# An attention stage between two expert layers: router work of each batch moved by steps, row scatters paced

## Chip, cores and metric

The kernel runs on one core of one Trainium2 chip. The metric is the device time of one execution in microseconds (us), lower is better. Engines are named as in the profile: PE (TensorE matmul), PEld (its weight loads), DVE (VectorE), ACT (ScalarE), POOL (GpSimd), SP (SyncE, which only issues transfers here).

## What is computed

The reference is a "macaron" block over x of 4 x 512 rows by 256: half an expert layer, attention, half an expert layer, each on a layer norm and each with a residual.

```python
x = x + 0.5 * ffn(layernorm(x), ...)   # router: top 4 of 16 experts, softmax gates
x = x + attn(layernorm(x), Wqkv, bqkv, Wo, bo)   # 16 heads of 16, causal, ALiBi slopes
x = x + 0.5 * ffn(layernorm(x), ...)
# ffn: logits = t @ gate_w.T + gate_b; vals, idx = top_k(logits, 4); gates = softmax(vals)
#      y = experts' MLP of the rows routed to them; delta = sum of gates * y
```

The routing is done by scattering each row, four times, into one region per expert in memory (`x_rows`), running the experts over tiles of 128 rows, and gathering back.

## The kernel before

Three stages follow one another in one program on all engines: `moe(0)`, `middle()` and `moe(1)`. Only `middle()` is changed. It combines the first expert layer, does the attention, and makes the router's work for the second expert layer.

The attention runs in 16 periods n (0 to 15). Four periods make a batch, and each handles four heads. A period has eight steps k (0 to 7). In every step the engines do, in the order in which the loops are written (each engine takes its instructions in that order):

- PE: `score_k` of period n (transposed scores, to be exponentiated), two `score_q` of period n+2 (scores used only for the row maximum; none in periods 14 and 15), and the side work of the step. After step 7 come the first half of `weigh` (probabilities times v), its second half in step 1 of the next period, `turn_max` in step 2 and `spread_sums` of period n-2 (inverse sums spread over rows).
- DVE: two `take_max` for the two `score_q` (line 1603, four widths), and its side work: `divide` of period n-2 after `spread_sums`, `invert` in step 6.
- ACT: one `exp`, and its side work.

`score_q(j)` waits for `take_max(j-2)`: two PSUM banks take turns. So PE stalls whenever DVE is more than two products late. `score_k(k)` waits for `exp(k-2)`.

The side work, placed by small tables (`z_turn`, `qk_piece`, `v_piece`, `out_piece`, `u_turn`) and by `batch(n, r, back_by)`, which names a batch when n % 4 is r. For a batch b whose attention has ended, it is: `project_out` in four pieces (PE, line 1277) and `add_out` (DVE, line 1640) give x; `moments`, `variance` (DVE), `root_of` (ACT), `normalise`, `centre` (DVE, lines 1647 to 1676) give u; `turn_u` (PE, line 1288), `row_hi`, `uT_out` (ACT), `row_lo` (DVE, line 1683); `make_gates` (PE, line 1297), `logits_out` (1690), `choose` (1698 to 1702), `spread_choice` (1707, 1708), `mark` (1714 to 1724) on DVE; `rank` (PE, 1306 to 1313), `locate` (DVE, 1731 to 1738), which makes the row numbers `row_to`; `exps` (ACT), `gates_out` (DVE). For the next batches there are the layer norm before attention (`moments_p`, `variance_p`, `norm_p`), `z_turn`, four `make_qk` in periods 4 and 8, two `make_v` in periods 5 and 9, and `combine` (DVE, line 1545) in step 3 of periods 0, 1, 4 and 5.

In the kernel before, the batch that ended with period 4b+3 has its `project_out` pieces at (period mod 4, step) = (1,6), (2,0), (2,3), (2,5), its norm at (2,6) to (3,2), `turn_u` at (3,3) and (3,5), `make_gates` at (3,7), `choose` to `mark` at (0,0) to (0,2), and `rank` and `locate` at (1,0). For batch 2 the last part stands behind period 15. Then comes the tail: batch 3 goes through all of this in one chain, up to its row numbers, its scatters and the loads of the second expert layer.

POOL issues 64 row scatters, four for each tile i of 128 rows (`scatter`, line 1124). Tile i follows in program order after period i+9's other POOL work, and waits only for its rows and for its batch's `row_to`. PSUM banks 6 and 7 are shared by all side work in the order of `seats`; each user waits until the user before has freed the bank.

## Time and profile before

| | us |
|---|---|
| Median of 3 runs | 1008.7 (1004.68, 1009.16, 1008.7) |
| Profiled execution | 1004.68, its span 1003.0 |
| Middle's periods 4 to 15 (from the end of the first half of period 3's `weigh`) | 489.4 to 687.7 |
| Tail: end of period 15 to the second expert layer's first matmuls | 687.7 to 743 |

Times are microseconds from the start of the span unless marked ns. A period's window here goes from the end of the first half of `weigh` of the period before to the end of its own; for period 15 it runs to the end of both halves. PEclk is the mean granted clock of TensorE as a share of 2.4 GHz: 1.00 is 2.4 GHz throughout, 0.50 is 1.2 GHz throughout. The rows by window have these columns: the window, its length, busy time and count of PE, PEld, DVE, ACT and POOL, then PEclk, the busy share of the DMA engines, and GB/s. A timeline's row is start, length, engine, line, operation, names and shapes, count, and in brackets the idle time before it and who ended it.

### The profile page before, as it was taken

To read this page: it belongs to the slowest core of one execution; us is meant where nothing else is said; L and a number is where in the kernel's file an instruction comes from. 1 tells how busy PE (TensorE), PEld (TensorE's weight loads), DVE (VectorE), ACT (ScalarE), POOL (GpSimd) and SP (SyncE) were. 2 spreads that over 40 slices of the span, in tenths; PEclk is the share of its full clock that TensorE was granted. 3 is DMA by queue.
4 is the path that set the end of the run, shared out by engine and by line. 5 is a ranking of instruction groups with operands and counts; after the bars stand their busy time and mean duration, and the time that the engine had idled before them with its cause. 6 is when DMAs were issued, how large, how long until landed. Compare 5 with 4: busy or idle time off the path is not lost.

```text
span 1003.0 us, 22336 instructions
## 1 busy us (share of the span) xinstructions
PE 742.1 (74%) x5722; PEld 442.0 (44%) x5722; DVE 613.6 (61%) x1961; ACT 444.7 (44%) x974; POOL 330.7 (33%) x356
## 2 busy tenths in 40 slices
PE   2222199998999926877888999887239999999930
PEld 2222066555656613233344454345226666666620
DVE  6898065555655556577677667737515566665547
ACT  2534055554555524244546544441125555555510
POOL 3777623333333313201001160233623333333320
PEclk9999999999999976687999898898569999999975
DMA  9773535544444343622120143244343333333348
GB/s 307 273 252 142 179 82 164 169 155 154 146 130 137 84 130 123 205 74 70 52 69 19 56 148 112 86 140 172 138 132 93 92 93 96 96 92 93 76 142 277
DMA packets 120111, 131.63 MB, mean 131 GB/s; under 512 B 39596, under 2 KB 101525, under 8 KB 119864
## 3 DMA queue, kind: packets, MB, share of 16 engines
q1 hardware_dynamic: 101656, 91.11, 30.5%
q0 software_dynamic: 13728, 34.64, 9.6%
q10 hardware_dynamic: 4608, 4.46, 1.3%
q8 instruction: 55, 0.90, 0.4%
q14 instruction: 64, 0.52, 0.2%
HBM read 69.54 MB, written 64.21 MB: 133 GB/s over the span
## 4 chain that ended last, share of the span: by engine, by line
PE 44%; SPq 14%; DVE 14%; issue 12%; POOL 6%; DMA 5%; ACT 2%; ACTq 2%; DVEq 0%; POOLq 0%
PE banks L406 12%; POOL x_rows L332 6%; PE banks L428 6%; PE banks L1232 4%; SPq L218 3%; PE banks L1187 3%; SPq L231 3%; SPq L217 3%; SPq L229 3%; PE banks L1277 3%; DVE pbh L1603 2%; DVE X L726 2%; PE banks L415 2%; PE banks L388 2%; PE banks L1164 2%
## 5 line engine op out<-in xcount | busy, mean ns | idle before, releaser
L340 POOL DMA_INDIRECT y_rows<-y,goal x158 | 155.7, 985 | 313.9 <-ACT y L498 300.7
L406 PE MATMUL banks<-w1s,rT 128*128 x948 | 232.0, 381 | 0.0
L688 DVE TENSOR_SCALAR pbh<-banks 128x256 f32<-128x256 f32 x158 | 67.1, 424 | 197.5 <-ACT pbh L484 197.5
L1603 DVE CUSTOM_DVE_ANT_0 pbh<-banks,maskq 128x128 bf16<-128x128 f32 (+3 forms) x256 | 115.5, 488 | 58.1 <-PE banks L1187 50.5
L1438 ACT ACTIVATE w2s<-banks 128x1024 f32<-128x1024 f32 (+3 forms) x128 | 88.1, 700 | 117.0 <-PE banks L1218 114.7
L406 PEld LDWEIGHTS banks<-w1s,rT 128*128 128x128 f16 x948 | 93.1, 98 | 95.8 <-issue 2.4
L428 PE MATMUL banks<-w2s,hsT 128*128 x948 | 129.2, 273 | 0.0
L484 ACT ACTIVATE pbh<-banks 128x256 f32<-128x256 f32 x158 | 60.5, 383 | 122.2 <-PE banks L406 122.2
L477 ACT ACTIVATE rT<-banks 128x512 f16<-128x512 f16 x158 | 93.6, 593 | 38.1 <-PE banks L388 37.6
L491 ACT ACTIVATE hsT<-pbh 128x256 f16<-128x256 f32 x158 | 65.8, 416 | 71.1 <-DVE pbh L696 71.0
L1187 PE MATMUL banks<-arena 63*128 63x128 f16 (+3 forms) x256 | 71.5, 328 | 33.8 <-DVE mx L1603 33.0
L428 PEld LDWEIGHTS banks<-w2s,hsT 128*128 128x128 f16 x948 | 92.1, 98 | 8.9
L388 PE MATMUL banks<-ident,row 128*128 128x128 f16 x632 | 62.2, 222 | 45.6 <-DMA goal<-x_rows 45.2
L1124 POOL DMA_INDIRECT x_rows<-row,row_to x64 | 61.8, 966 | 97.4 <-DVE row_to L1736 79.1
L388 PEld LDWEIGHTS banks<-ident,row 128*128 128x128 f16 x632 | 47.4, 98 | 86.8 <-DMA goal<-x_rows 54.8
L332 POOL DMA_INDIRECT x_rows<-row,row_to x64 | 70.5, 1102 | 34.1 <-issue 19.2
L703 DVE TENSOR_TENSOR hsT<-pbh,hsT 128x256 f16<-128x256 f32 x158 | 67.2, 425 | 22.9 <-ACT hsT L491 1.0
L696 DVE SCALAR_TENSOR_TENSOR pbh<-pbh 128x256 f32<-128x256 f32 x158 | 67.2, 425 | 5.4
L415 PE MATMUL banks<-ident,hsT 128*128 128x128 f16 x632 | 61.0, 219 | 11.2 <-issue 7.6
L710 DVE COPY hsT<-banks 128x512 f16<-128x512 f16 x158 | 66.0, 418 | 4.0 <-PE banks L415 3.8
L498 ACT ACTIVATE y<-banks 128x256 f32<-128x256 f32 x158 | 58.1, 368 | 8.5 <-PE banks L428 8.2
L402 PE MATMUL banks<-bias,pick 128*128 128x512 f16 x158 | 60.4, 383 | 0.0
(238 smaller groups left out, 1068.0 us busy)
## 6 DMA issues: line engine op xcount, KB each, us to landing
row<-x_rows SPq DMA_DIRECT2D x158, 128.0 KB
arena<-in_w SPq DMA_DIRECT2D x16, 512.0 KB, 6.4
w1s<-y_rows SPq DMA_DIRECT2D x16, 512.0 KB, 4.8
arena<-y_rows SPq DMA_DIRECT2D x16, 512.0 KB, 7.9
qk_split<-w1s SPq DMA_DIRECT2D x48, 128.0 KB
arena<-qk_split SPq DMA_DIRECT2D x64, 96.0 KB, 2.3
w_lent<-w1s SPq DMA_DIRECT2D x22, 256.0 KB
w1s<-w_lent SPq DMA_DIRECT2D x11, 512.0 KB, 4.4
```

The lines of the kernel that those rows point to most:

```text
L332: pool.indirect_dma_start(x_rows[m], bass.IndirectOffsetOnAxis(ap=row_to[:, i, k:k + 1], axis=0), row[:, i % NR, :], None).then_inc(scatte ...
L340: pool.indirect_dma_start(y_rows[m], bass.IndirectOffsetOnAxis(ap=goal[:, c, :], axis=0), y[:, n % NY, :], None, bounds_check=K * T - 1, o ...
L388: mm = pe.transpose(bank16[n % 2][:, q * P:(q + 1) * P], rows[:, c, q * P:(q + 1) * P], ident16[:, :])
L406: mm = pe.matmul(o, rT[:, n % 2, 2 * r + k, :], w1s[:, bass.ds(e, 1), k, w, :], start=False, stop=(k == HC - 1 and w == 1))
L415: mm = pe.transpose(bank16[4 + n % 2][:, q * P:(q + 1) * P], hs[:, n % 2, q, :], ident16[:, :])
L428: mm = pe.matmul(o, hT[:, n % 2, 2 * r + k, :], w2s[:, bass.ds(e, 1), k, w, :], start=False, stop=(k == 1 and w == 1))
L477: act.activation(rT[:, n % 2], bank16[n % 2][:, 0:512].rearrange("p (q n) -> p q n", q=4), ACT.Copy).then_inc(each("rT"), 1)
L696: dve.scalar_tensor_tensor(h[:, n % 2, :], p[:, n % 2, :], GELU_LIMIT, b[:, n % 2, :], ALU.min, ALU.mult).then_inc(each("h"), 1)
L703: dve.tensor_tensor(hs[:, n % 2, 2:4, :], h[:, n % 2, :].rearrange("p (k n) -> p k n", k=2), hs[:, n % 2, 0:2, :], ALU.subtract).then_inc( ...
L1187: pe.matmul(bank[j % 2][:, 0:(i + 1) * P], stacks[0][at:at + HALF - 1, pair, i * P:(i + 1) * P], stacks[1][at:at + HALF - 1, pair, 0:(i + ...
L1438: act.activation(probs[j][:, 2 * pl:2 * pl + 2, :], banks[:, first:first + 2, 0:SEQ - j * P], ACT.Exp, scale=0.25).then_inc(s("exp"), 1)
L1603: dve.tensor_tensor_reduce(junk[:, (n * U + j) % 3, 0:W], bank[j % 2][:, 0:W], maskq[:, SEQ - W:], 1.0, -3e38, ALU.add, ALU.max, mx[:, n % ...
```

## The change

- `project_out` pieces move to (1,4), (1,6), (1,7), (2,0); `turn_u` to (2,5), (2,7); the norm of the batch to (2,1) to (2,4); `make_gates` to (3,3), `choose` to `mark` to (3,4) to (3,6), `rank` to (3,7), `locate` to (0,0) of the following period. `row_lo` goes to (2,6) and (3,0), `exps` to (3,5), `gates_out` to (0,2).
- `spread_sums` moves from step 4 to step 1, `divide` from step 4 to the head of step 2.
- On DVE, `divide`, `add_out`, `locate` and `logits_out` stand at the head of a step, ahead of its two `take_max`; an `add_out` stands in the step after its `project_out`.
- Batch 2's `choose`, `spread_choice`, `mark` and `rank` go from behind period 15 into it; `locate(2)` comes directly behind it.
- `scatter` of tiles 0 to 7 goes into periods 8 to 15, one tile in each, with each of the four issues waiting for two more `score_k` steps. Tiles 8 to 11 wait for four points of the tail; tiles 12 to 15 are as before.

No instruction is added or taken away except waits. `seats` is changed to match and is left out below.

```diff
             def out_piece(n, k):
-                t = {(1, 6): 0, (2, 0): 1, (2, 3): 2, (2, 5): 3}.get((n % 4, k))
+                t = {(1, 4): 0, (1, 6): 1, (1, 7): 2, (2, 0): 3}.get((n % 4, k))
             def u_turn(n, k):
-                pair = {(3, 3): 0, (3, 5): 1}.get((n % 4, k))
+                pair = {(2, 5): 0, (2, 7): 1}.get((n % 4, k))
...
+                def scatter(i, paced):
+                    b = i // TPB
                     pool.wait_ge(route("row_hi"), NT + i + 1)
-                    pool.wait_ge(route("row_to"), B + i // TPB + 1)
+                    pool.wait_ge(route("row_to"), B + b + 1)
                     for k in range(K):
+                        if paced:
+                            pool.wait_ge(s("scores_k"), (b + 2) * QG * KS + i % TPB * KS + 2 * k + 2)
...
-                    if n >= 9:
-                        scatter(n - 9)
-                for i in range(PERIODS - 9, NT):
-                    scatter(i)
+                    if 2 * QG <= n < NU:
+                        scatter(n - 2 * QG, True)
+                scatter(8, False)
+                pool.wait_ge(s("o_copied"), NU)
+                scatter(9, False)
+                pool.wait_ge(s("oT"), NU)
+                scatter(10, False)
+                pool.wait_ge(s("x"), NT)
+                scatter(11, False)
+                for i in range(12, NT):
+                    scatter(i, False)
...
-                        if k == 0 and batch(n, 1, -2) is not None:
-                            rank(batch(n, 1, -2))
+                        if k == 7 and batch(n, 3, -1) is not None:
+                            rank(batch(n, 3, -1))
-                        if k == 4 and n >= 2:
+                        if k == 1 and n >= 2:
                             spread_sums(n - 2)
-                        if k == 7 and batch(n, 3, -1) is not None:
+                        if k == 3 and batch(n, 3, -1) is not None:
                             make_gates(batch(n, 3, -1))
...
                 for n in range(NU):
                     for k in range(KS):
+                        if k == 2 and n >= 2:
+                            divide(n - 2)
+                        piece = out_piece(n, k - 1) if k else out_piece(n - 1, KS - 1)
+                        if piece:
+                            add_out(*piece)
+                        if k == 0 and batch(n, 0, -2) is not None:
+                            locate(batch(n, 0, -2))
+                        if k == 4 and batch(n, 3, -1) is not None:
+                            logits_out(batch(n, 3, -1))
...
                         b = batch(n, 2, -1)
                         if b is not None:
-                            if k == 6:
+                            if k == 1:
                                 dve.wait_ge(s("x"), b * TPB + TPB)
                                 moments(b)
-                            if k == 7:
+                            if k == 2:
                                 variance(b)
+                            if k == 4:
+                                normalise(b)
+                                centre(b)
+                            if k == 6:
+                                row_lo(b, 0)
+                                row_lo(b, 1)
...
                             if k == 0:
+                                row_lo(b, 2)
+                                row_lo(b, 3)
+                            if k == 4:
                                 choose(b)
-                            if k == 1:
+                            if k == 5:
                                 spread_choice(b)
-                            if k == 2:
+                            if k == 6:
                                 mark(b)
```

What this does to the order of the engines, at three places. In these lists `ISA pbh,mx<-banks,maskq` is a `take_max` and `BN_STATS` is `moments`.

DVE, before, period 10 step 6 to period 11 step 1 (batch 1's norm): two `take_max` stand between `moments` and `variance`, and four more follow before the first `normalise` instruction.

```order
L1647 BN_STATS stats<-X 128x6 x4
L1603 ISA pbh,mx<-banks,maskq 128x384
L1603 ISA mx 128x1
L1603 ISA pbh,mx<-banks,maskq 128x512
L1603 ISA mx 128x1
L1652 BN_AGGR mv<-stats 128x2 x4
L1655 TENSOR_SCALAR shifted<-mv 128x4
L1656 TENSOR_SCALAR shifted<-mv 128x4
```

DVE, after, period 10 steps 4 and 5: `normalise` and `centre` follow one another with no `take_max` between.

```order
L1671 TENSOR_TENSOR newton<-root 128x8
L1672 TENSOR_TENSOR newton<-newton,shifted 128x8
L1673 TENSOR_SCALAR newton<-newton 128x8
L1674 TENSOR_TENSOR norm<-root,newton 128x8
L1675 TENSOR_SCALAR scale<-norm 128x4
L1676 TENSOR_SCALAR grow<-norm 128x4
L1677 SCALAR_TENSOR_TENSOR drop<-mv,norm 128x4
L1686 SCALAR_TENSOR_TENSOR y<-X,mv,normw 128x256 x4
L1613 ISA pbh,mx<-banks,maskq 128x384
```

In the kernel before, two `take_max` stood between the last `normalise` instruction (line 1667) and `centre` (line 1676).

PE, before, period 10 steps 3 and 4: a `project_out` piece (`banks<-w1s,oT`), the scores of step 4 and `spread_sums`; another piece follows in step 5.

```order
L1277 MATMUL banks<-w1s,oT 128x256 x4
L1210 MATMUL banks<-arena 128x256 x2
L1214 MATMUL banks<-later_than,row_of 128x64 x2
L1218 MATMUL banks<-later_than,row_of 128x128 x2
L1187 MATMUL banks<-arena 128x128
L1187 MATMUL banks<-arena 128x256
L1244 MATMUL banks<-oT,spread_sum 128x512
```

PE, after, the end of period 9 and the start of period 10: the pieces of steps (1,7) and (2,0) with `weigh` between. From here to `turn_u` (`banks<-ident,y`) in step 5, PE has no side work but the second half of `weigh`, `spread_sums` and `turn_max`.

```order
L1286 MATMUL banks<-w1s,oT 128x256 x4
L1241 MATMUL banks<-w2s,arena 17x512 x4
L1241 MATMUL banks<-w2s,arena 17x384 x4
L1219 MATMUL banks<-arena 128x512 x2
L1223 MATMUL banks<-later_than,row_of 128x64 x2
L1227 MATMUL banks<-later_than,row_of 128x128 x2
L1196 MATMUL banks<-arena 128x128
L1196 MATMUL banks<-arena 128x256
L1286 MATMUL banks<-w1s,oT 128x256 x4
```

PE, the end of period 15. Before: `make_gates` of batch 2 stands directly ahead of `weigh`, and its `rank` behind `spread_sums`.

```order
L1297 MATMUL banks<-gatew,hsT 128x16 x8
L1232 MATMUL banks<-w2s,arena 17x512 x4
L1232 MATMUL banks<-w2s,arena 17x384 x4
L1232 MATMUL banks<-w2s,arena 17x256 x4
L1232 MATMUL banks<-w2s,arena 17x128 x4
L1244 MATMUL banks<-oT,spread_sum 128x512
L1306 MATMUL banks<-mask,before 128x64
```

After: `make_gates` is gone four steps up, and `rank` stands ahead of `weigh`.

```order
L1315 MATMUL banks<-mask,before 128x64
L1318 MATMUL banks<-mask,ones 128x48
L1318 MATMUL banks<-mask,ones 128x32
L1318 MATMUL banks<-mask,ones 128x16
L1322 MATMUL banks<-mask,ones 128x16 x4
L1241 MATMUL banks<-w2s,arena 17x512 x4
```

## Rows read from the trace of the kernel before

**Rows 1.** The page: its first line, and one group of its part 5.

```profile
span 1003.0 us, 22336 instructions
...
L1603 DVE CUSTOM_DVE_ANT_0 pbh<-banks,maskq 128x128 bf16<-128x128 f32 (+3 forms) x256 | 115.5, 488 | 58.1 <-PE banks L1187 50.5
```

**Rows 2.** Busy time of the engines by window, one for each period 5 to 15.

```profile
507.10:524.20 17.10, 14.35 (x136) 7.59 (x137) 13.06 (x47) 6.47 (x10) 0.47 (x1) 1.00 0.22 68
524.20:540.30 16.10, 15.81 (x136) 8.53 (x132) 12.58 (x52) 9.33 (x18) 2.78 (x4) 1.00 0.07 21
540.30:558.90 18.60, 15.35 (x119) 7.55 (x123) 14.85 (x65) 9.87 (x19) 0.00 (x0) 0.86 0.16 44
558.90:576.60 17.70, 16.72 (x140) 6.13 (x134) 11.77 (x53) 11.39 (x19) 4.12 (x4) 0.95 0.19 56
576.60:591.70 15.10, 14.42 (x145) 7.76 (x146) 11.55 (x47) 6.47 (x10) 9.85 (x11) 1.00 0.49 156
591.70:607.30 15.60, 14.90 (x128) 8.05 (x128) 10.13 (x40) 6.50 (x10) 6.02 (x7) 1.00 0.27 90
607.30:623.80 16.50, 14.74 (x121) 7.22 (x125) 13.36 (x61) 9.33 (x18) 0.00 (x0) 0.85 0.38 114
623.80:639.70 15.90, 13.03 (x116) 4.96 (x110) 10.54 (x53) 6.58 (x11) 0.00 (x0) 0.84 0.22 70
639.70:657.70 18.00, 16.13 (x122) 7.59 (x118) 10.22 (x43) 6.47 (x10) 11.51 (x12) 0.72 0.58 191
657.70:671.10 13.40, 12.49 (x114) 7.25 (x112) 3.48 (x11) 6.48 (x10) 3.84 (x4) 1.00 0.19 69
671.10:687.70 16.60, 13.20 (x126) 7.65 (x122) 9.23 (x46) 8.53 (x17) 0.00 (x0) 0.79 0.22 66
```

**Rows 3.** Timeline of DVE, periods 10 to 12: start, length, engine, line, operation.

```profile
605.31 1.34 DVE L1647 BATCH_NORM_STATS2 stats<-X 128x6 f32<-128x256 f32 x4
...
607.64 0.37 DVE L1652 BATCH_NORM_AGGREGATE mv<-stats 128x2 f32<-128x6 f32 x4
...
610.02 0.16 DVE L1661 TENSOR_TENSOR newton<-root 128x8 f32<-128x8 f32 x1
...
611.72 1.67 DVE L1676 SCALAR_TENSOR_TENSOR y<-X,mv,normw 128x256 f32<-128x256 f32 x4
...
622.20 0.66 DVE L1690 SCALAR_TENSOR_TENSOR logits<-banks,norm,gateb 128x16 f32<-128x16 f32 x4 [0.41 <-PE banks L1297]
...
626.48 0.40 DVE L1698 MAX8 top<-logits 128x8 f32<-128x16 f32 x4
...
629.75 0.42 DVE L1714 TENSOR_TENSOR pbh<-pbh,kth 128x256 f32<-128x256 f32 x1
...
631.07 0.55 DVE L1603 CUSTOM_DVE_ANT_0 pbh<-banks,maskq 128x384 bf16<-128x384 f32 x1
```

**Rows 4.** Timeline of PE: side work at full clock, then `weigh` at half clock.

```profile
583.72 1.12 PE L1244 MATMUL banks<-oT,spread_sum 128*128 128x512 f32 x2
...
587.42 1.99 PE L1277 MATMUL banks<-w1s,oT 128*128 128x256 f32 x8
...
589.97 1.70 PE L1232 MATMUL banks<-w2s,arena 128*17 128x512 f32 x16
...
612.35 0.74 PE L1288 MATMUL banks<-ident,y 128*128 128x128 f32 x4
...
620.21 1.96 PE L1297 MATMUL banks<-gatew,hsT 128*128 128x16 f32 x16
622.09 3.19 PE L1232 MATMUL banks<-w2s,arena 128*17 128x512 f32 x16
```

**Rows 5.** Timeline of DVE: the cast of `spread_choice` in period 8.

```profile
564.21 1.07 DVE L1707 CAST topf<-topi 128x16 f32<-128x16 uint32 x1
```

**Rows 6.** Timelines of DVE and POOL in the tail.

```profile
691.30 0.96 DVE L1625 RECIPROCAL pbh<-banks 128x128 f32<-128x128 f32 x1
...
716.41 0.96 POOL L1124 DMA_INDIRECT x_rows<-row,row_to  x1 [4.24 <-DVE row_to L1736]
```

More of the change, by code:

```diff
@@ L1353, in tensor @@
                             turn_u(*u_turn(n, k))
-                        if k == 0 and batch(n, 1, -2) is not None:
-                            rank(batch(n, 1, -2))
+                        if k == 7 and batch(n, 3, -1) is not None:
+                            rank(batch(n, 3, -1))
                         if k == 1 and n >= 1:
@@ L1360, in tensor @@
                             turn_max(n + 1)
-                        if k == 4 and n >= 2:
+                        if k == 1 and n >= 2:
                             spread_sums(n - 2)
-                        if k == 7 and batch(n, 3, -1) is not None:
+                        if k == 3 and batch(n, 3, -1) is not None:
                             make_gates(batch(n, 3, -1))
@@ L1370, in tensor @@
                 spread_sums(NU - 2)
-                rank(B - 2)
                 spread_last()
@@ L1518, in scalar @@
                             make_z(n // 4 + 2, 2 * (k - 4) + 1)
+                        b = batch(n, 2, -1)
+                        if b is not None:
+                            if k == 3:
+                                root_of(b)
+                            if k in (5, 7):
+                                row_hi(b, k - 5)
+                                row_hi(b, k - 4)
+                            if k in (6, 7):
+                                uT_out(b, k - 6)
                         b = batch(n, 3, -1)
                         if b is not None:
-                            if k == 0:
-                                root_of(b)
-                            if k in (3, 5):
-                                row_hi(b, k - 3)
-                                row_hi(b, k - 2)
-                            if k in (4, 6):
-                                uT_out(b, (k - 4) // 2)
-                        if k == 2 and batch(n, 0, -2) is not None:
-                            exps(batch(n, 0, -2))
+                            if k == 5:
+                                exps(b)
                 act.wait_ge(route("pad_at"), 2)
@@ L1819, in vector @@
                             v_out(*v_piece(n, k))
-                        if k == 4 and n >= 2:
-                            divide(n - 2)
                         if k == 6 and n >= 1:
                             invert(n - 1)
-                        if out_piece(n, k):
-                            add_out(*out_piece(n, k))
                         b = batch(n, 2, -1)
                         if b is not None:
-                            if k == 6:
+                            if k == 1:
                                 dve.wait_ge(s("x"), b * TPB + TPB)
@@ L1837, in vector @@
-                            if k == 2:
-                                centre(b)
-                            if k in (5, 6):
-                                row_lo(b, 2 * (k - 5))
-                                row_lo(b, 2 * (k - 5) + 1)
-                            if k == 7:
-                                logits_out(b)
-                        b = batch(n, 0, -2)
-                        if b is not None:
                             if k == 0:
+                                row_lo(b, 2)
@@ L1858, in vector @@
-                choose(B - 2)
-                spread_choice(B - 2)
-                mark(B - 2)
+                        if k == 2 and batch(n, 0, -2) is not None:
+                            gates_out(batch(n, 0, -2))
+                locate(B - 2)
                 divide(NU - 2)
-                locate(B - 2)
                 divide_last()
```

18 lines of the change are left out of this document (4 added, 14 removed).

## Prediction

> **What bounds the kernel now.** I read the page for the span (1003.0 us in a profiled execution of 1004.68), then the windows by period, then the timelines of DVE and PE inside them. The two expert layers are untouched, so only the middle counts. The windows [rows 2] show that no single engine bounds a period: PE is busy 12.5 to 16.7 us of 13.4 to 18.6, and DVE 3.5 to 14.9. What matters is where DVE's long pieces stand. `score_q` may run only two products ahead of `take_max`, so a long DVE piece stalls PE unless PE has side work of its own in the same step. Periods 9 and 10 show the good case: PE 14.42 of 15.1 and 14.90 of 15.6 us busy, clock 1.00. Periods 7, 11 and 12 show the bad one: PE idles 3.3, 1.8 and 2.9 us, and the granted clock falls to 0.84 to 0.86. At half clock the first half of `weigh` takes 3.19 us where it takes 1.70 at full clock [rows 4].
>
> How much of each window is slow clock can be worked out. Period 10 has 14.90 us of PE work at full clock with three `project_out` pieces of 1.99 [rows 2, 4], of which each adds about 1.95 after overlap, so a bare period is about 9.1. Period 13 is a bare period plus one piece and a small `rank`, 11.4, but shows 16.13: 4.7 us are clock. The same sum for 7, 8, 11, 12, 14 and 15 gives about 2.2, 1.7, 2.2, 3.6, 0.5 and 3. About 18 us of PE time in periods 7 to 15 is slow clock, part of it hidden in waits.
>
> **The change, part by part.** I write out periods at full clock, step by step, with the durations of rows 1, 3 and 4: two `take_max` 0.7 (narrow) or 1.2 (wide), in all 16 x 0.488 = 7.8 us [rows 1]; `moments` 1.3; `variance` 0.6 (from 607.64, three small operations); `normalise` 1.1 (from 610.02 to 611.72, less two narrow `take_max`); `centre` 1.6; `logits_out` 0.66; `choose` 1.0; `mark` 1.3 (629.75 to 631.07) [rows 3]; `add_out` 0.4 (estimate, by one `take_max` of its width); PE's pieces by rows 4; `score_k` 0.3 to 0.5 and a `score_q` pair 0.3 or 0.5 a step (estimates: eight of each, `weigh` 2.5, `spread_sums` 1.1 and `turn_max` 0.6 give the bare 9.1).
>
> *Periods 1 mod 4* (5, 9, 13) get two more `project_out`. They were PE bound or nearly so. Period 9: 15.1 + 2 x 1.95 less `rank` 0.3 = 18.8. Period 5: the 3.9 us, less 0.8 because the first piece now runs in the shadow of `combine`, where `spread_sums` (1.12) ran before: 17.1 + 3.1 = 20.2. Period 4 loses that same filler beside its `combine`: 17.7 + 1.0. Period 13: 9.1 + 3 x 1.95 + 0.3 waiting = 15.4 at full clock, where 18.0 stands now.
>
> *Periods 2 mod 4* (6, 10, 14) are the heart. Period 10, from its start: PE runs `score`s and the last piece to 2.8. DVE adds it (3.2), takes two wide maxima (4.6), `moments` (5.9), `divide` (6.7), two maxima (7.6), `variance` (8.2), two wide maxima (9.4), ACT makes the root beside them, then two maxima (10.3), `normalise` (11.5), `centre` (13.1). PE has, in steps 2 to 4, only scores and `turn_max`: it is ready with step 4's products at 9.8, then waits for `centre` at 12.3 before `turn_u` (0.74). DVE's backlog holds `score_q` of steps 6 and 7 to 14.6 and 15.6; the second `turn_u` and `weigh` (1.70) end at 18.0. Against 15.6 now: +2.4, though PE's work falls by 2.4. Period 6 has the same with the next batch's `variance_p`, `norm_p` and `zT_lo` in it, and `turn_u` of step 7 must wait for bank 7 until `zT_lo` has freed it: 20.8 against 16.1. Period 14 has no `take_max`; x, `moments`, `variance`, root, `normalise` and `centre` are one chain from 2.8 to 9.9, and `weigh` ends at 12.6 against 13.4.
>
> *Periods 3 mod 4* (7, 11, 15) lose `normalise`, `centre` and `turn_u`, and get `choose` to `mark` behind `make_gates`. Period 11: gates done at 7.9, `logits_out` 8.6, maxima, `choose` 10.5, maxima 11.8, `spread_choice` 12.4, maxima, `mark` 14.5, `rank` 14.9, `weigh` 16.6. That is 16.5 now, so nothing is gained: `rank` stands ahead of `weigh`, and the `mark` it waits for holds `weigh` up. Period 7, with a z turn at its head, 17.5 against 18.6. Period 15 has no maxima, so gates to mask takes about 4.3: gates done at 6.1, mask 10.4, both halves of `weigh` to 13.3, against 16.6.
>
> *Periods 0 mod 4* lose `choose` to `mark`, and get `locate` at their head, which hides beside `weigh`. Period 12: 13.1 written out; the same writing out of the present period 12 gives 14.1 where 15.9 stands, so I take 13.9. Period 8 is bound by four `make_qk`: 15.5 against 17.7.
>
> A rule of the skill bears on period 8. The cast of `spread_choice` took 1.07 us there [rows 5], beside a POOL subtraction, and is far longer than the other small pieces. The Trainium skill, in "SBUF — State Buffer", section "Who interferes with whom", says that DVE in a two-port mode and GpSimd exclude each other for a whole instruction. The trace agrees with it here. By this rule the cast's move is worth 0.9 us once; it lies inside the 2.2 us that period 8 gains.
>
> *The scatters.* They cost PE, DVE and ACT nothing that I find: with 10 to 12 of them in periods 9 and 13, period 9 ran at 15.1 us and clock 1.00 [rows 2]. Pacing them is worth between 0 and, if period 13's whole slow clock were theirs, 4.7; I take 0 by period 9, the nearest row. Added waits hold only the scatters queued behind them on POOL. Nobody needs those rows before the second expert layer, except that `row_hi` and `mark` reuse the row buffer eight tiles later; the last paced scatter comes with the last `score_k` of period 15, long before `row_hi` of batch 3.
>
> *The tail.* Batch 2's scatters already end 4.24 us before batch 3's row numbers [rows 6]; having them sooner shortens nothing. `divide_last` starts at 691.30; `locate(2)` in front of it goes, between 0 and 1.3 us (the price of `mark`), but `spread_sums` and its bank hold `divide_last` just as long: I take 0.3. The last 16 scatters and the pads stay.
>
> **The sum.** Periods 4 to 15 now: 17.7, 17.1, 16.1, 18.6, 17.7, 15.1, 15.6, 16.5, 15.9, 18.0, 13.4, 16.6 = 198.3. Written out for the change: 18.7, 20.2, 20.8, 17.5, 15.5, 18.8, 18.0, 16.6, 13.9, 15.4, 12.6, 13.3 = 201.3. So +3.0, less 0.3 in the tail: +2.7 at full clock throughout. But the same writing out of the present periods 5 to 15 comes to some 11 us less than measured, and that difference is slow clock not hidden by waits. If the change had as much, it would cost +13.5. PE's long idle times are in periods 6, 10 and 14 (about half idle from 6 to 16 us into the period) and in steps 4 to 7 of 7 and 11, so slow stretches will come, but some fall on stretches that wait anyway. I take half: +8. Against the profiled execution 1004.7 + 8 = 1012.7; the median of the runs lies 4.0 above it, so **1017**.
>
> The Trainium skill, "TensorE: Matmul & The Clock Gate", part 1, says that the default state is throttled and that activity releases it. It speaks against this change, which takes filler work from the periods where DVE is long. By that rule alone the sum would be the +13.5 case, 1022; without any slow clock it is +2.7, 1011. The trace agrees as far as it goes: periods 7, 11 and 12, where PE idled, have 0.84 to 0.86.
>
> **Rivals.** (a) *Clock stays up*: the written sum of +2.7, time 1007 to 1013. For it: the denser periods 5, 9 and 13 keep PE busy, and period 13 alone shows 4.7 us of slow clock to win. Against: the idle in 6 and 10. (b) *Faster*: DVE's pieces in periods 6 and 10 hide after all beside the last piece and `weigh`, so these periods stay at 16.1 and 15.6. That is 4.7 + 2.4 = 7.1 less than written: 2.7 - 7.1 = -4.4, and with half a microsecond or more from pacing -5 to -8, time 1001 to 1004. It decides at whether `centre` ends before 10 us into period 10; DVE's own sum to that point is 13. (c) *The inverse comes back late*: `spread_sums` now stands three steps sooner behind `invert` of the period before, and the small transfer between them may hold PE. Some 4 us lie between, and a row scatter took no longer than that to land; the price would be up to 0.5 us in each of 13 periods, 1023. (d) *The change does not do what it says*: the order shows `rank` a period sooner, so no chance of its own; that it does so and nothing waits for it is part of my forecast.
>
> **How the numbers follow.** About 0.5%, 5 us, is what a measurement can tell from no change. Forecast (5 to 14 us slower): 0.50. (c): 0.10, slower. (a): 0.27, mostly within 5 us: I give same 0.26. (b): 0.13. So slower 0.61, same 0.26, faster 0.13. The range takes in the lower part of (a) and (b)'s upper end, 1003, and the full slow clock with some of (c), 1026; under 2 in 10 is left out.
>
> **What would show it.** Right: period 10 longer than before (about 18) with DVE busy through its steps 1 to 6 and PE waiting for `take_max`; period 9 near 18.8; PE clock below 1.00 in periods 10 to 12; periods 13 to 15 together 4 to 7 us shorter; the tail within 1 us of the present one. Wrong: period 10 at 15 to 16, or a clock of 1.00 from period 9 through 13, or a tail shorter by more than 1 us.

## Result and profile after

| | before | after |
|---|---|---|
| Median, us | 1008.22 (8 runs, 1004.68 to 1009.16) | 1024.16 (8 runs, 1020.04 to 1025.83) |
| Profiled execution, us | 1004.68 | 1023.92 |
| Its span, mean PEclk | 1003.0, 0.909 | 1022.2, 0.894 |
| Periods 4 to 15, us | 198.1 | 216.9 |
| PE in them, us busy, idle | 176.1, 22.0 | 180.9, 36.0 |

The ratio is 1.016, 95% interval 1.0139 to 1.0182: the change costs 16 us by the medians. The two profiled executions lie 19.2 us apart, because that of before is 3.5 us below its median. Of these 19.2, 18.8 are in periods 4 to 15 (from the end of the first half of period 3's `weigh` to the end of period 15's). PE accounts for them so: its idle time there grew by 14.0 us, its busy time, in which slow clock shows, by 4.7. The two whole stretches, before and after, columns as in [rows 2]:

```profile
489.53:687.62 198.09, 176.13 (x1492) 86.07 (x1492) 132.80 (x556) 98.66 (x169) 42.88 (x44) 0.91 0.27 85
489.05:705.93 216.88, 180.87 (x1500) 88.03 (x1500) 134.19 (x560) 99.27 (x170) 45.36 (x46) 0.86 0.25 77
```

The page of after, first line and the group that answers to [rows 1]: the same work on DVE, but it stands idle for PE 8.5 us longer ahead of its maxima.

```profile
span 1022.2 us, 22336 instructions
...
L1613 DVE CUSTOM_DVE_ANT_0 pbh<-banks,maskq 128x128 bf16<-128x128 f32 (+3 forms) x256 | 115.6, 488 | 67.3 <-PE banks L1196 59.0
```

Busy time by window of after, periods 4 to 15, columns as in [rows 2].

```profile
489.18:509.60 20.42, 16.14 (x128) 6.08 (x126) 12.21 (x42) 11.29 (x18) 4.34 (x4) 0.92 0.18 51
509.60:531.70 22.10, 19.68 (x156) 11.31 (x154) 13.99 (x49) 6.48 (x10) 0.53 (x1) 0.92 0.22 66
531.70:553.90 22.20, 17.09 (x124) 7.94 (x126) 17.03 (x73) 12.53 (x25) 3.09 (x4) 0.77 0.07 20
553.90:572.50 18.60, 14.99 (x132) 7.20 (x132) 13.74 (x64) 6.96 (x12) 0.00 (x0) 0.77 0.09 23
572.50:589.00 16.50, 15.73 (x128) 6.08 (x130) 8.74 (x38) 11.29 (x18) 3.78 (x4) 0.95 0.20 59
589.00:607.50 18.50, 17.70 (x152) 10.28 (x154) 10.92 (x41) 6.47 (x10) 8.54 (x9) 1.00 0.43 140
607.50:626.10 18.60, 15.29 (x124) 7.25 (x122) 13.35 (x58) 9.56 (x18) 3.83 (x4) 0.82 0.20 56
626.10:643.80 17.70, 14.45 (x128) 6.91 (x130) 13.04 (x63) 6.47 (x11) 3.95 (x4) 0.77 0.38 124
643.80:656.70 12.90, 10.40 (x105) 4.64 (x106) 8.60 (x38) 6.47 (x10) 3.84 (x4) 0.92 0.33 113
656.70:674.20 17.50, 15.30 (x128) 8.43 (x126) 9.40 (x37) 6.40 (x10) 3.83 (x4) 1.00 0.45 151
674.20:690.40 16.20, 12.25 (x108) 5.98 (x106) 7.53 (x28) 9.45 (x18) 3.83 (x4) 0.79 0.26 77
690.40:705.90 15.50, 11.69 (x126) 5.89 (x122) 5.63 (x29) 5.89 (x10) 5.80 (x6) 0.71 0.22 77
```

(Their ends are rounded, so they add up to 216.7.) The periods 5, 6 and 10 of before had clock 1.00 [rows 2]. After, period 10 has 0.82 and period 6 has 0.77; only 9 and 13 are at 1.00. The lengths in us, before, as the prediction wrote them out at full clock, and as measured:

| period | 4 | 5 | 6 | 7 | 8 | 9 | 10 | 11 | 12 | 13 | 14 | 15 | sum |
|---|---|---|---|---|---|---|---|---|---|---|---|---|---|
| before | 17.7 | 17.1 | 16.1 | 18.6 | 17.7 | 15.1 | 15.6 | 16.5 | 15.9 | 18.0 | 13.4 | 16.6 | 198.3 |
| written out | 18.7 | 20.2 | 20.8 | 17.5 | 15.5 | 18.8 | 18.0 | 16.6 | 13.9 | 15.4 | 12.6 | 13.3 | 201.3 |
| measured | 20.4 | 22.1 | 22.2 | 18.6 | 16.5 | 18.5 | 18.6 | 17.7 | 12.9 | 17.5 | 16.2 | 15.5 | 216.7 |

**Period 4** was underestimated by half its growth and more. Timeline of PE after, from `weigh` of period 3 on; the lines are `weigh` (1241), `spread_sums` (1253), `turn_max` (1205), `score_q` (1196), `make_qk` (1173).

```profile
485.99 3.06 PE L1241 MATMUL banks<-w2s,arena 128*17 128x512 f32 x16
...
492.91 1.09 PE L1253 MATMUL banks<-oT,spread_sum 128*128 128x512 f32 x2 [0.33 <-PE banks L1241]
...
494.85 0.60 PE L1205 MATMUL banks<-ident,mx 128*4 128x128 f32 x4 [0.32 <-DVEq L1628]
...
501.86 0.75 PE L1196 MATMUL banks<-arena 63*128 63x384 f16 x2 [3.62 <-DVE mx L1613]
502.53 2.74 PE L1173 MATMUL banks<-w1s 128*128 128x512 f16 x6
```

The same place before:

```profile
482.42 2.07 PE L1244 MATMUL banks<-oT,spread_sum 128*128 128x512 f32 x2
...
487.83 1.70 PE L1232 MATMUL banks<-w2s,arena 128*17 128x512 f32 x16
...
493.24 0.34 PE L1210 MATMUL banks<-arena 64*128 64x384 f16 x2 [0.18 <-PE banks L1232]
...
500.77 0.73 PE L1187 MATMUL banks<-arena 63*128 63x384 f16 x2 [2.33 <-DVE mx L1603]
501.43 1.47 PE L1164 MATMUL banks<-w1s 128*128 128x512 f16 x6
```

`spread_sums` now stands directly behind `weigh` and waits 0.33 us for it, where a score waited 0.18 before. `turn_max` now follows directly on `divide`, which frees its bank, and waits 0.32. The wait for `combine` grows by 1.29, since `spread_sums` no longer fills it. And `make_qk` behind that wait takes 2.74 instead of 1.47. Behind the longer wait the clock is low. The slow `weigh` of period 3 (3.06) is another matter: before, a slow stretch stood a little sooner, on `spread_sums` of period 3 (2.07, where 1.12 is full clock [rows 4]). From one `weigh` to the next, period 3 fell from 15.7 to 13.9 us while period 4 rose from 17.5 to 21.9, so part of the growth was moved from period 3.

**Period 10**, timeline of DVE, the rows that answer to [rows 3] (`moments`, `variance`, first of `normalise`, `centre`), and then PE's (`turn_u`, `weigh`):

```profile
611.82 1.40 DVE L1657 BATCH_NORM_STATS2 stats<-X 128x6 f32<-128x256 f32 x4
...
614.62 0.37 DVE L1662 BATCH_NORM_AGGREGATE mv<-stats 128x2 f32<-128x6 f32 x4
...
617.08 0.16 DVE L1671 TENSOR_TENSOR newton<-root 128x8 f32<-128x8 f32 x1
...
618.22 1.67 DVE L1686 SCALAR_TENSOR_TENSOR y<-X,mv,normw 128x256 f32<-128x256 f32 x4
```

```profile
618.85 1.08 PE L1297 MATMUL banks<-ident,y 128*128 128x128 f32 x4 [1.25 <-DVE y L1686]
...
622.49 1.11 PE L1297 MATMUL banks<-ident,y 128*128 128x128 f32 x4
623.53 2.56 PE L1241 MATMUL banks<-w2s,arena 128*17 128x512 f32 x16
```

The period begins at 607.5, so `centre` ends at 12.4 (written out: 13.1) and `turn_u` waits for it. `turn_u` takes 1.08 and 1.11 where it took 0.74 at full clock [rows 4], and `weigh` 2.56 where 1.70.

**The end.** PE's `rank` in period 15, DVE's `divide_last`, and POOL's first scatter of batch 3:

```profile
701.13 0.21 PE L1315 MATMUL banks<-mask,before 128*128 128x64 f16 x1 [1.93 <-DVE mask L1729]
```

```profile
709.85 0.96 DVE L1635 RECIPROCAL pbh<-banks 128x128 f32<-128x128 f32 x1 [1.28 <-PE banks L1260]
```

```profile
734.78 0.96 POOL L1126 DMA_INDIRECT x_rows<-row,row_to  x1 [11.34 <-DVE row_to L1746]
```

From the end of period 15 (705.93) to that scatter is 28.9 us; before it was 716.41 - 687.7 = 28.7 [rows 6]. POOL now idles 11.34 us ahead of it, where it idled 4.24. The row numbers did come sooner, and nothing was waiting for them: what POOL waits for is batch 3's numbers.

### The profile page after: what moved, and what is told of

Read it like the earlier page. It is cut to its first block, busy times and chain, and to the rows that moved or that the text cites. A ratio compares the mean times of both kernels' runs of the same rounds, so it can differ in the third digit from the quotient of the medians.

```text
span 1022.2 us, 22336 instructions
## 1 busy us (share of the span) xinstructions
PE 749.1 (73%) x5722; PEld 443.9 (43%) x5722; DVE 613.6 (60%) x1961; ACT 444.8 (44%) x974; POOL 330.7 (32%) x356
## 4 chain that ended last, share of the span: by engine, by line
PE 48%; DVE 14%; SPq 14%; issue 11%; POOL 6%; DMA 3%; ACT 2%; ACTq 2%; DVEq 0%; POOLq 0%
PE banks L406 13%; PE banks L428 6%; POOL x_rows L332 6%; PE banks L1241 5%; SPq L218 3%; PE banks L1196 3%; SPq L231 3%; SPq L217 2%; SPq L229 2%; PE banks L1173 2%; PE banks L415 2%; DVE X L726 2%; PE banks L388 2%; DVE pbh L1613 2%; PE banks L402 2%
## 5 line engine op out<-in xcount | busy, mean ns | idle before, releaser
L688 DVE TENSOR_SCALAR pbh<-banks 128x256 f32<-128x256 f32 x158 | 67.1, 425 | 198.1 <-ACT pbh L484 198.1
L332 POOL DMA_INDIRECT x_rows<-row,row_to x64 | 70.5, 1102 | 34.1 <-issue 19.2
```

Source lines behind the costliest of these rows:

```text
L332: pool.indirect_dma_start(x_rows[m], bass.IndirectOffsetOnAxis(ap=row_to[:, i, k:k + 1], axis=0), row[:, i % NR, :], None).then_inc(scatte ...
```

## Experiments

The theory after the result, which the runs below bear out only in part: the walk through the periods is right, and what it lacked is PE's clock behind longer waits, most of it set off by the move of `spread_sums`. The rivals: the two new short waits of each period (0.47 us, 12 or 14 times); the norm chain in periods 2 mod 4; the paced scatters. "Stretch" is periods 4 to 15 of the one profiled execution; a period's clock differs between executions, so a single period is weaker evidence than a median. The ratio is to runs of the kernel before on the same chip; it need not be the quotient of the two medians exactly. The last column is PE's busy and idle time in the stretch (with filler, busy holds the filler too).

| run | median, us | ratio | stretch, us | PE busy, idle |
|---|---|---|---|---|
| before (beside after; e1 to e4; e5 to e7; e8 to e10) | 1008.2, 1007.9, 1007.3, 1007.3 | 1 | 198.1 | 176.1, 22.0 |
| e1_spread_only | 1016.41 | 1.0096 (1.0063 to 1.0129) | 208.4 | 177.4, 31.0 |
| e2_spread_out | 1018.34 | 1.0128 (1.0078 to 1.0178) | 208.9 | 178.4, 30.5 |
| e3_spread_out_norm | 1023.82 | 1.0172 (1.0114 to 1.0231) | 216.7 | 183.6, 33.1 |
| after | 1024.16 | 1.016 (1.0139 to 1.0182) | 216.9 | 180.9, 36.0 |
| e4_after_unpaced | 1023.55 | 1.0161 (1.011 to 1.0212) | 214.7 | 179.0, 35.8 |
| e5_after_spread4 | 1024.1 | 1.0174 (1.0108 to 1.0239) | 217.3 | 186.8, 30.5 |
| e6_after_filler | 1023.44 | 1.0162 (1.009 to 1.0234) | 218.2 | 188.8, 29.4 |
| e7_before_filler | 1000.62 | 0.9935 (0.9901 to 0.997) | 194.6 | 175.9, 18.8 |
| e8_spread_filler | 1014.49 | 1.0064 (1.0037 to 1.0091) | 204.9 | 178.0, 26.9 |
| e9_after_spread4_filler | 1016.67 | 1.0107 (1.0061 to 1.0152) | 212.3 | 184.8, 27.5 |
| e10_spread_not45 | 1009.09 | 1.0044 (1.0012 to 1.0076) | 201.7 | 173.4, 28.4 |

### The change put together part by part: e1 to e4

**e1**: before, with `spread_sums` and `divide` alone moved.

```diff
-                        if k == 4 and n >= 2:
+                        if k == 1 and n >= 2:
                             spread_sums(n - 2)
...
+                        if k == 2 and n >= 2:
+                            divide(n - 2)
...
-                        if k == 4 and n >= 2:
-                            divide(n - 2)
```

> The kernel before with one part of the change: spread_sums from step 4 to step 1, divide from step 4 to the head of step 2. The profile after shows two short waits that were not there: spread_sums begins 0.33 us after the matmul before it, and turn_max waits 0.32 us for divide, in each of 14 periods; and combine in periods 4 and 5 loses a filler of 1.1 us. Theory A (the cost lies in where the norm of a batch now stands): these waits are mostly taken up elsewhere, so 1 to 3 us slower than before. Theory B (the cost is these waits): 14 x 0.65 = 9 us slower, over half of the whole 16.

Half of the whole cost is here, 8.6 us by the medians: the size that theory B gave, though e10 will show another make-up. Of the 10.3 us of stretch, 9.1 are PE's idle time and 1.2 its busy time. Windows of periods 4 and 5 of e1, and PE in them (`score_q` 1187, `make_v` 1174):

```profile
491.32:511.91 20.59, 16.31 (x130) 6.15 (x130) 12.20 (x42) 11.30 (x18) 4.37 (x4) 0.92 0.18 52
511.91:532.52 20.61, 16.17 (x136) 8.50 (x138) 13.24 (x47) 6.37 (x10) 0.49 (x1) 0.83 0.21 61
```

```profile
504.13 0.77 PE L1187 MATMUL banks<-arena 63*128 63x384 f16 x2 [3.62 <-DVE mx L1603]
...
523.72 0.95 PE L1187 MATMUL banks<-arena 63*128 63x384 f16 x2 [3.78 <-DVE mx L1603]
524.61 2.74 PE L1174 MATMUL banks<-w1s 128*128 128x256 f16 x12
```

Periods 4 and 5 take 20.6 us each, where 17.7 and 17.1 stood at clock 1.00: 6.4 of the stretch's 10.3 us.

**e2**: e1, with the `project_out` pieces moved. **e3**: e2, with `moments` to `centre`, `root_of`, `turn_u`, `row_hi`, `uT_out` and `row_lo` moved as well. The first pair of lines is from e2's edit, the second from e3's; the rest of both is left out.

```diff
-                t = {(1, 6): 0, (2, 0): 1, (2, 3): 2, (2, 5): 3}.get((n % 4, k))
+                t = {(1, 4): 0, (1, 6): 1, (1, 7): 2, (2, 0): 3}.get((n % 4, k))
...
-                pair = {(3, 3): 0, (3, 5): 1}.get((n % 4, k))
+                pair = {(2, 5): 0, (2, 7): 1}.get((n % 4, k))
```

> The run e1_spread_only plus the four project_out pieces and their add_out moved as in the change; the norm, turn_u, make_gates, rank and the scatters stay as before. Theory A: periods 5, 9 and 13 grow by 3 to 4 us each, periods 6, 10 and 14 shrink by about as much, since both are nearly PE bound: 0 to 3 us over e1. A rival (concentration of PE work is itself the cost): 6 us or more over e1.

> The run e2_spread_out plus the norm chain of a batch (moments to centre, root_of, turn_u, row_hi, uT_out, row_lo) in periods 2 mod 4 as in the change; make_gates, choose to mark, rank, locate and the scatters as before. Theory A: this is the part that costs, since DVE has up to 19 us of work in period 6 and 15 in period 10: 6 to 10 us over e2, and periods 6 and 10 near 20.8 and 18. Theory B: under 3 us over e2.

By the medians the spread move adds 8.6 us, the pieces 1.9, the norm chain 5.5, and what is left (gates, `choose` to `mark`, `rank`, `locate`, the scatters) 0.3: e3 already has the time of after. By the stretches it is 10.3, 0.5, 7.8 and 0.2; a stretch is one execution, and e2's (1011.51) lies 6.8 us below its median. The pieces came out inside the 0 to 3 us expected for them. The norm chain's 5.5 lie just under the 6 to 10 expected, its 7.8 inside; periods 6 and 10 took 21.6 and 18.5 us, near the 20.8 and 18 written out.

**e4**: after, without the waits that pace the scatters.

```diff
-                        if paced:
-                            pool.wait_ge(s("scores_k"), (b + 2) * QG * KS + i % TPB * KS + 2 * k + 2)
...
-                scatter(8, False)
-                pool.wait_ge(s("o_copied"), NU)
```

> The changed kernel without the paced waits and without the four waits of the tail: each scatter goes as soon as its rows and row numbers are there. Theory: the scatters cost the other engines nothing, so the time is that of the changed kernel, 1024 within 2 us. Rival (pacing slows something, or protects something): 3 us or more faster, or slower.

The medians of e4 and after differ by 0.6 us, less than either's interval. Pacing is worth nothing that can be told, as the prediction took it.

### Is `spread_sums` the half that can be given back? e5 and e10

**e5**: after, with `spread_sums` in step 4 again, `divide` at the head of step 5, the first `project_out` piece in (1,5).

```diff
-                        if k == 1 and n >= 2:
+                        if k == 4 and n >= 2:
                             spread_sums(n - 2)
...
-                        if k == 2 and n >= 2:
+                        if k == 5 and n >= 2:
                             divide(n - 2)
```

> The changed kernel with spread_sums back in step 4, divide at the head of step 5, and so the first project_out piece at (1,5) instead of (1,4). Everything else of the change stands. Theory B now (half of the cost is the new place of spread_sums: one wait of 0.32 us of turn_max behind divide in 14 periods, a longer drain, and no filler beside combine, each with slow clock behind it): it gives back what e1 cost, 7 to 9 us, so 1015 to 1017. Theory A (packing alone): under 3 us back.

Nothing comes back, where 7 to 9 us were expected. Period 4 is as before, 17.55 us at clock 1.00. Period 5 takes most of it, 25.6 us for 22.1 in after, and period 7 takes 2.3 us more. Period 5's window, and its PE timeline from the wait for `combine` on (`make_v` 1183, `project_out` 1286).

```profile
507.36:532.95 25.59, 21.94 (x153) 12.40 (x154) 13.99 (x49) 6.47 (x10) 0.50 (x1) 0.80 0.19 57
```

```profile
517.61 0.95 PE L1196 MATMUL banks<-arena 63*128 63x384 f16 x2 [2.55 <-DVE mx L1613]
518.49 2.74 PE L1183 MATMUL banks<-w1s 128*128 128x256 f16 x12
...
522.14 3.78 PE L1286 MATMUL banks<-w1s,oT 128*128 128x256 f32 x8 [0.90 <-DVEq L1601]
...
529.33 1.99 PE L1286 MATMUL banks<-w1s,oT 128*128 128x256 f32 x8
```

The clock is low behind the wait (0.50 from 516.8 to 527.0), and the densest PE work of the kernel, which the change has packed there, runs its first part at 1.2 GHz: a piece takes 3.78 instead of 1.99. So the costs of the two moves don't add. In these executions either of them came with a low clock somewhere in periods 4 and 5.

**e10**: e1, but periods 4 and 5 keep `spread_sums` and `divide` in step 4, beside `combine`.

```diff
-                        if k == 4 and n >= 2:
+                        if k == (4 if n in (4, 5) else 1) and n >= 2:
                             spread_sums(n - 2)
...
+                        if k == 2 and n >= 2 and n not in (4, 5):
+                            divide(n - 2)
```

> The kernel before with spread_sums in step 1 and divide at the head of step 2 in every period but 4 and 5, where both stay in step 4 beside combine. The full move took 1016.41 us against 1007.9 for the kernel before, with periods 4 and 5 at 21.93 and 20.61 us against 17.55 and 17.08. If the cost is the lost cover beside combine and the slow clock behind it, these two return to 17.5 and 17.1 and the whole falls to 1007.5 to 1010. If the cost is the two new waits in every period, only 1 us comes back, 1015 to 1016. Period 6 (16.73 in the full move, 15.63 before) tells whether the slow clock of period 5 reached into it.

The cost of the move falls from 8.6 to 1.8 us by the medians, from 10.3 to 3.6 by the stretches, and less by the ratios (1.0096 to 1.0044); e10's ten times scatter over 10.5 us. The cover beside `combine` and what follows its loss are most of it by the first two, about half by the third. Not all that came back stands in the two periods that the edit restores: of the 6.7 us of stretch between e1 and e10, 2.6 are in periods 6 to 15, whose order is the same in both.

The two short waits, still there in the other periods, cost something. Against before, from one `weigh` to the next, periods 6, 9 and 10, at clock 1.00 in both, are longer by 1.1, 0.6 and 1.3 us, and they are so in e1 as well. Periods 7 and 11 grow by 0.8; 8, 12, 13 and 15 shrink by 0.4 to 1.2, 13 and 15 at a higher clock (0.89 for 0.72 and 0.79). All of 6 to 15 together are only 1.0 us longer, since PE's idle time in the stretch grew by 6.4 us and its busy time fell by 2.8. The small sum is thus a cost of order and a gain of clock, of which the second is one execution's. Windows of periods 4 and 5 of e10:

```profile
488.43:505.98 17.55, 14.97 (x129) 5.77 (x130) 12.12 (x42) 11.22 (x18) 4.26 (x4) 1.00 0.21 60
505.98:525.61 19.63, 16.89 (x137) 8.88 (x138) 13.15 (x47) 6.47 (x10) 0.49 (x1) 0.83 0.22 64
```

Period 5 shows a clock of 0.83 here and 1.00 in [rows 2], with the same instructions in the same order and the same wait for `combine` (2.54 us in both). A wait of that length is sometimes followed by a low clock and sometimes not; the longer one of 3.62 us in period 4 was in each of the five profiled executions that have it (e1 to e4 and after). A count over all runs stands below.

### Holding the clock with filler: e6 to e9

Each of these adds pairs of score products, made from operands that are there anyway, ahead of a real `score_k`, into the same bank, which the real one then overwrites. They fill waits of PE and change no result. A table says how many pairs stand at which (period, step).

```diff
+                    for _ in range(FILL.get((n, k), 0)):
+                        for half in range(2):
+                            pe.matmul(o[half][:, :], stacks[1][rows[half], pair, j * P:(j + 1) * P],
+                                      stacks[0][rows[half], pair, :], start=True, stop=False,
+                                      skip_group_check=True)
```

**e6**: after, with 1 to 6 pairs in steps 3 to 7 of periods 0, 1, 4 to 7, 10, 11, 14 and 15.

> The changed kernel with extra matmuls that compute nothing needed: copies of score_k's first pair, 512 columns wide, whose result the real pair overwrites. They stand where PE waits for DVE (1 to 6 pairs of 0.43 us in 19 steps), less than the wait in each. If slow clock behind idle stretches is part of the cost, the granted clock rises over the 0.77 to 0.82 of periods 6, 7, 10 and 11 and the time falls by 4 to 10 us; if the clock costs nothing because DVE bounds these stretches, the time stays or rises by 1 to 3.

No gain, where 4 to 10 us were expected if the clock rose. Windows of its periods 5 and 6:

```profile
507.81:528.30 20.49, 18.71 (x158) 10.69 (x160) 13.99 (x49) 6.48 (x10) 0.49 (x1) 1.00 0.24 71
528.30:550.69 22.39, 17.82 (x134) 8.37 (x136) 17.12 (x73) 12.43 (x25) 3.08 (x4) 0.80 0.08 20
```

The clock of period 5 rose from 0.92 to 1.00, and from one `weigh` to the next it fell from 22.07 to 20.49 us. That is no proof of the filler: e3 and e4, without any, have period 5 at 1.00 and 20.5 us too. Period 6 rose from 0.77 only to 0.80, and 7, 12 and 13 gave the gain back (1.4, 0.6 and 1.8 us longer).

**e7**: before, with `FILL = {(0,5):6, (1,5):6, (2,5):1, (4,5):4, (5,5):4, (7,0):1, (7,4):1, (11,4):1, (12,3):2, (15,1):1, (15,2):1, (15,7):2}`.

> The kernel before with the same kind of filler in 12 of its own waiting steps (periods 0, 1, 4 and 5 beside combine, 7, 11, 12, 15). Some 18 us of its PE time in periods 7 to 15 is slow clock, and periods 0 to 2 run at 0.83: if idle brings the slow clock, 3 to 8 us faster than before; if not, the same or 1 to 2 slower.

Faster than the kernel before, by 0.65% (0.3 to 1.0). Windows of its periods 13 and 15:

```profile
643.64:658.49 14.85, 12.50 (x120) 6.10 (x122) 10.23 (x43) 6.51 (x10) 8.78 (x10) 0.94 0.48 155
671.89:686.79 14.90, 12.44 (x130) 6.56 (x130) 9.16 (x45) 8.53 (x17) 0.00 (x0) 0.89 0.23 74
```

Period 13 falls from 18.00 us at 0.72 to 14.9 at 0.94, beside 10 scatters for 12; and in e2 it stands at 1.00 beside 12. So the slow clock of that period was not the scatters'. That the filler won it is not shown by this window: e1 and e10, without filler, have period 13 at 15.5 us and 0.89. The filler's gain rests on the ten times. In periods 4 and 5 it stood in waits that had cost nothing: both are as long as before (17.56 and 17.08 us) at the same clock of 1.00.

**e8**: e1 with the table of e7, and 6 pairs in place of 4 at (4,5) and (5,5).

> The kernel before with spread_sums moved to step 1 and divide to the head of step 2, and with the overwritten filler products in PE's waits that made the kernel before faster (1000.62 us there), two more in step 5 of periods 4 and 5. The filler changes no result. What it asks: how much of the move's 8.6 us is slow clock behind the longer waits for combine, and how much the two new short waits of each period (0.33 us before spread_sums, 0.32 before turn_max). Theory C (clock): with the clock held the move costs only the lost cover of combine, about 2 us in periods 4 and 5, so 1002 to 1004. Theory W (waits): 14 periods times 0.47 us come on top, 6.6, so 1007 to 1010, with the extra time spread over all periods. I expect W for the larger part, since the waits are there at any clock.

Slower than either theory: 13.9 us above e7 by the medians, though its profiled execution (1008.98) is one of its fastest, and 10.3 by the stretch, as e1 stands to before. Filler did not hold the clock in period 4, so theory C was not put to its test. Six pairs there shorten the wait from 3.62 to 2.32 us, 0.22 us a pair, half of the 0.43 that e6's expectation gave. Its PE timeline from `weigh` of period 3 on, and its window:

```profile
482.75 3.19 PE L1240 MATMUL banks<-w2s,arena 128*17 128x512 f32 x16
...
498.79 0.73 PE L1187 MATMUL banks<-arena 63*128 63x384 f16 x2 [2.32 <-DVE mx L1611]
499.45 2.58 PE L1164 MATMUL banks<-w1s 128*128 128x512 f16 x6
```

```profile
485.94:506.57 20.63, 17.65 (x140) 7.08 (x142) 12.21 (x42) 11.40 (x18) 4.36 (x4) 0.92 0.18 54
```

**e9**: e5 with the table of e7, less (7,4), (11,4) and (15,7), and one pair each at (6,2) to (6,5) and (10,4).

> The changed kernel with spread_sums back in step 4, as before, but now with the overwritten filler products in the waits for combine and in PE's gaps of periods 6, 7, 10, 12 and 15. Without the filler it took 1024.1 us, and period 5 took 25.59 us, its three packed project_out pieces and its weigh at a clock of 0.80 behind a 2.55 us wait for combine. If the slow clock is what ate the move's gain, period 5 falls to 20 to 21.5 us and the whole to 1015 to 1018. If it is the order itself (the pieces wait for divide and for their banks), period 5 stays above 23.5 and the whole above 1021.

As expected of the clock: 7.4 us less than e5, inside the 1015 to 1018 given; period 5 is just above the 20 to 21.5. That period, and the first `project_out` piece in it:

```profile
506.17:528.04 21.87, 19.04 (x160) 10.79 (x162) 13.90 (x49) 6.48 (x10) 0.50 (x1) 1.00 0.22 67
```

```profile
519.51 1.99 PE L1294 MATMUL banks<-w1s,oT 128*128 128x256 f32 x8 [0.95 <-DVEq L1609]
```

The same order as e5, 3.7 us shorter, the piece at 1.99 again, and its wait for the bank that `make_v` held unchanged (0.95 for 0.90). This is the cleanest price of the clock in the study: 3.7 us for period 5. It is not the price of the change. Nearly the same filler gave before 6.6 us and this order 7.4, so with filler in both the gap is still 16 us by the medians (e9 above e7) and 17.7 by the stretches. Of the latter, 4.8 and 4.0 are in periods 5 and 9, at clock 1.00 in both runs: the order itself, with two more `project_out` pieces in each. Another 5.2 are in period 6, at 0.85 for 1.00, where order and clock are not told apart. Periods 6 and 10 took 20.78 and 16.92 us between `weigh`s in both e5 and e9, filler or not.

## Why the prediction was right, and where its size was off

The forecast was slower by 8 us; it is 16, and 1024 lies in the upper part of the range. The miss is larger than the 7 us between 1017 and 1024: for the profiled execution the sum gave 1012.7 and 1023.9 was measured, 11.2 more. The 4.0 us added for the median came from one execution of before that lay low, and after's median is only 0.2 above its profiled execution. That the addition brought the figure nearer to 1024 is luck. Step by step:

- **Periods 2 mod 4, the heart: right for 10, short for 6 and 14.** Period 10 was written out as 18.0 and took 18.6, with DVE's chain up to 0.8 us ahead of the times given and PE waiting 1.25 for `centre`. The closeness is in part luck: both `turn_u` and `weigh` were slower than at full clock, by 1.6 us together, which the shorter chain partly offset. Period 6: 20.8, measured 22.2, of which 1.4 are its `weigh` at half clock (3.09 for 1.70). Period 14: 12.6, measured 16.2 at clock 0.79. Here the walk took full clock for a chain in which PE has next to nothing to do.
- **Periods 1 mod 4: 9 right (18.8, measured 18.5 at clock 1.00), 5 and 13 about 2 us short.** Period 5 lacked clock: e3 and e4 have it at 1.00 and 20.5 us, for 20.2 written. Period 13 did not: it took 17.5 at clock 1.00, for 15.4 written, so the walk itself was short there, and the 2.6 us that it was to win came out as 0.5.
- **Periods 3 and 0 mod 4**: 7 and 11 about 1 us longer than written, at clock 0.77; 12 one shorter, 8 one longer. Period 15 was to win 3.3 and won 1.1: PE waited 1.93 for `mark`, at 0.71. So one of the signs named failed: periods 13 to 15 together were to be 4 to 7 us shorter and are 1.2 longer (49.2 for 48.0). The other signs held, but for PE in period 10, which waits for `centre`, and for `take_max` only by short waits.
- **`spread_sums`: underpriced.** The sum had 1.0 for the lost filler of period 4, for period 5 a saving of 0.8 because a piece of `project_out` takes its place, and nothing for the two new short waits of each period. e1 measured 10.3 us of stretch for this move alone, 6.4 of them in periods 4 and 5, and e10 gave back most of it by the medians. But e5 shows that the 16 us do not hang on it: with this move undone and the others kept, the time is the same. In period 4 its parts, from one `weigh` to the next (21.93 in e1, 17.55 before), are: `weigh` of period 3 at half clock, 3.04 - 1.70 = 1.34; the two short waits 0.15 + 0.32; the wait for `combine`, 3.62 - 2.33 = 1.29; `make_qk` at half clock, 2.74 - 1.47 = 1.27 (all but the first from after's rows). Together 4.4, all of the difference. The two clock terms are 2.6 of it, but the first was moved from period 3, which became 1.9 us shorter in e1; what is new is 1.8 of waits and 1.3 of clock.
- **The slow clock term: mis-sized.** I took 5 us, half of the some 11 that the writing out left over before (a remainder; no row shows it). Measured against written out, periods 4 to 15 are 216.7 - 201.3 = 15.4 us longer, which holds period 13's 2.1 of order besides the clock. PE's two times agree. Between the present at full clock, 198.3 - 11 = 187.3, and the 201.3 written out lie 14.0 us of order, and PE's idle time grew by 14.0. The match is closer than the walk deserves, since its single periods are off by up to 3.6. The clock term was to fall from 11 to 5, and PE's busy time rose by 4.7. So the full term, the case written as +13.5, was nearer. The reason given for halving it, that some slow stretches fall on waits anyway, did not carry: much of it is paid behind the waits, on `make_qk`, `project_out`, `turn_u` and `weigh`.
- **The inverse (c)**: no row shows a wait for it; `spread_sums` waits for `weigh`. **Clock stays up (a), faster (b)**: refuted by the windows of 6 and 10. **Scatters and pacing at 0**: right (e4). **Tail**: 0.2 us longer where 0.3 shorter was taken, inside the 1 us allowed; nothing was gained by row numbers that came sooner.

The Trainium skill, "TensorE: Matmul & The Clock Gate", part 1, says that the throttled state is the default and activity releases it. The trace agrees so far that periods 6 and 10, where PE's idle time rose from 0.3 and 0.7 us to 5.1 and 3.3, went from 1.00 to 0.77 and 0.82. By that rule alone the prediction had 1022, 2 us from the measured time; on the profiled execution it is 1018 against 1023.9. I took half of the term.

**What stays open.** Why the clock fell behind a 2.54 us wait in e10 and not in before, with the same instructions around it, no row tells. It may be much of the spread between executions (before 999 to 1012, e10 1005 to 1016); I only argue this. Over the twelve profiled executions, periods 4 and 5, the wait for `combine` and whether `make_qk` or `make_v` behind it took longer than at full clock (1.47 to 1.50 us):

| wait left, us | slow behind it | not slow |
|---|---|---|
| 3.62 to 3.78 | 6 of 6: after, e1 (both periods), e2, e3, e4 | none |
| 2.32 to 2.55 | 5 of 9: e5, e6, e8 (both), e10 | before (both), e5, e10 |
| 1.47 to 1.75 | 2 of 9: after, e2 (1.75 both) | e3, e4, e6, e7 (both), e9 (both) |

The move of the norm chain was not run alone, so how much of its 5.5 to 7.8 us in e3 is order and how much clock stays open.

## What to carry to other kernels

Before moving a piece of PE work, look at what it fills. A small product beside a long run of DVE work is cover twice over: it shortens the wait, and a shorter wait was less often followed by a low clock (the table above). Price its loss with the work behind the wait at half speed, above all if dense work was packed there; and before winning back a slow clock by moving work, try overwritten products in the waits of the order that stands, which here gave 7 us where the moves cost 16. When a clock seems to explain a slower order, compare PE's busy and idle time first: here 14.0 of 18.8 us were idle time, and filler in both orders left the gap at 16. Making something ready sooner is worth nothing until a row shows someone waiting for it: POOL's idle ahead of its last scatters went from 4.24 to 11.34 us, and the tail did not move.

## What was unexpected of the hardware

- The costs of the two parts of the change are not additive: stretches of 208.4 us (`spread_sums` alone), 217.3 (the rest), 216.9 (both), against 198.1.
- The fp32 `spread_sums` directly behind `weigh` waits 0.33 us for it; a fp16 score in that place waits 0.18.
- The clock behind a wait was not settled by the wait's length: of nine waits of 2.3 to 2.6 us five were followed by slow products, and of nine of 1.5 to 1.75 us still two. A busier PE ahead of the wait did not save it: e8's period 4 had PE busy for 17.65 us, e1's for 16.31, and both were at 0.92.
